# Windowed attention layers: another order on every engine, and the keys' rotated parts summed in PSUM by VectorE

## The chip, the cores and the metric

The kernel runs on one core of one Trainium2 chip, as one program of six stages in a row. The metric is device time in microseconds from start to end of the program. TensorE makes the matrix products and transposes (into PSUM), VectorE and ScalarE work on PSUM and SBUF, GpSimd on SBUF alone, and SyncE issues the DMAs. Engines run side by side and meet through semaphores; each takes its own instructions in the order in which they are written.

## The reference

Two model layers are computed on 2048 tokens of width 128. The first adds three things to its input: a causal attention, and, beside it, a stack of six layers of windowed attention with a gated feed-forward net. The change lies in that stack. Cut to what matters:

```python
def attn_layer(x, Wqkv, qs, ksc, Wo):                 # 16 heads of 64, windows of 32 tokens
    q, k, v = heads_of(x @ Wqkv)
    q = l2norm(q) * qs
    k = l2norm(k) * ksc
    q = q * cos * scale + rotate_half(q) * sin * scale
    k = k * cos * inv + rotate_half(k) * sin * inv
    return merge(local_attention(q, k, v)) @ Wo       # each window sees itself and the one before

def ffn_layer(x, g, bln, W1, b1, W2, b2):
    xn = (x - mean) / sqrt(var + 1e-05) * g + bln
    a, gate = split(xn @ W1 + b1)                     # 341 columns each
    return a * gelu(gate) @ W2 + b2

for i in range(6):
    x = attn_layer(shift_tokens(x), ...) + x
    x = ffn_layer(shift_tokens(x), ...) + x
```

## The kernel before

`windowed_layers` holds the stack. A layer is 16 tiles of 128 tokens; 4 tiles are a chunk of 512. All six layers run as one pipeline of 96 **slots**: slot n attends for tile n, and on the way projects tile n + 2, and makes scores for tile n + 1. The first four slots have no feed-forward work; then a loop of five turns of 16 slots (n from 4 to 19); then the last layer written out. The feed-forward net of the chunk that attention has just finished is spread over four slots, by f = n % 4 (slot 0 to slot 3 below). In every engine's program a function `slot` writes the order out by hand.

**TensorE** (`slot`, L890): `project` v and k of tile n + 2 as split products (L83 to L85: high and low halves of weights and tokens), wait for the exponential, transpose the probabilities (L792), project q, `values` (L837, into psD), `hats` (transposes of the normalised keys and queries of tile n + 1), transposes of the attended heads, `scores` of tile n + 1 (L813, L819, into psD again), output product (L921). `beside` places the feed-forward pieces between these: the transposes F and back B, the gate products G0 to G2, the up products U0 to U2 (L858), and the down product Y (L865). Transposes, feed-forward products and output product share the two banks of psC in strict turns: `Turns.WITH_FFN` lists the order for each f, and `take` waits until the piece two turns earlier has been copied out, by VectorE for the names in `BY_DVE`, otherwise by ScalarE.

**ScalarE** copies v out of PSUM (L950), squares k and q (L956), copies the transposed pieces (L960), makes the halo of the keys (L972), the feed-forward shift, normalising, and Gelu (L1022), the high half of the shifted tokens (`shifted_hi`, L985), and the exponential (L965). Gelu and the exponential each load a table.

**VectorE** (`slot`, L1202): row sums of the probabilities (L1147, L1150); `rotate` of the keys, cosine part and sine part from psB to t1 and t2 in SBUF (L1122, L1124); the sum of squares (L1130); `weighted` (L1155), which divides the values by the row sums and frees psD for the scores; the same three steps for the queries (from psA); then `subtract_maximum` (L1136, L1140) and the residual (L1163). With slot 0 come the statistics (L1171 to L1179) and the low half of the shifted tokens (`shifted_lo`, L1101, L1102), with slot 1, ahead of everything else, the offsets (L1183), with slot 2 the three gatings (L1190), with slot 3 the FFN output (L1199).

**GpSimd** (`finish`, L1260) handles keys and then queries of tile n + 2:

```python
nc.gpsimd.tensor_tensor(t1[:, x, :], t1[:, x, :], t2[:, x, :], ALU.add).then_inc(pchain, 1)
nc.gpsimd.tensor_scalar(ss[:, x, :], ss[:, x, :], 1e-24, None, ALU.max).then_inc(pchain, 1)
nc.gpsimd.tensor_tensor(rn[:, x, :], ss[:, x, :], m.minus_half[:, 0:H], ALU.pow).then_inc(pchain, 1)
```

and last the product of t1 with rn (L1270), which `hats` transposes in the slot after. In slot 0 it makes the reciprocal deviation of the feed-forward tokens at its end (L1292).

**SyncE** (`windows`) copies v into the window layout with ten DMAs a tile, once the values of two tiles earlier are done; the next copy of v by ScalarE waits for them.

## Time and profile before

| | us |
|---|---|
| median of 3 runs | 3749.31 (3748.22 to 3757.33) |
| profiled execution | 3757.01 |
| its span in the trace | 3755.2 |
| the windowed stack, about | 750 to 2720 |

| engine | busy in the whole span |
|---|---|
| TensorE, products | 3181.9 us (85%) |
| VectorE | 2607.6 us (69%) |
| GpSimd | 2377.5 us (63%) |
| ScalarE | 2009.8 us (54%) |

A busy share is a mean over stages that are built differently. For one stage its slots have to be looked at: what each engine does in a slot, and on what it waits.

### The profile page before, as it was taken

What the parts mean: (1) busy time and instruction counts of PE and PEld (TensorE: products, weight loads), DVE (VectorE), ACT (ScalarE), POOL (GpSimd) and SP (SyncE); (2) the same over time, 40 slices, a digit from 0 to 9 for tenths busy, and PEclk for the clock granted to TensorE, in tenths of its full rate; (3) what the DMA queues carried; (4) which work ended last, traced back from release to release, by engine and by line L of the source; (5) the groups of instructions that cost most, each with busy time, mean ns of one, the idle gap of its engine ahead of it and who ended that gap; (6) DMA issues with size and microseconds to landing.
All of it is one profiled execution on the core that took longest, in us unless ns stands there. A gap on an engine that the chain in (4) does not pass through costs nothing. (4 is left out here: it accounts for less than half of the span.)

```text
span 3755.2 us, 99957 instructions
## 1 busy us (share of the span) xinstructions
PE 3181.9 (85%) x39684; PEld 2030.4 (54%) x39684; DVE 2607.6 (69%) x3513; ACT 2009.8 (54%) x3078; POOL 2377.5 (63%) x1381
## 2 busy tenths in 40 slices
PE   5898989778888888888888888888838999999899
PEld 2444444366666666666666666666623444444377
DVE  3666766577776776777677667777555777777767
ACT  2555555445555555555555555555415666776533
POOL 3434444388877777687778777777506777777700
PEclk9999999989999999999999999999968999999999
DMA  1000000022222213222212222122100000000000
GB/s 39 8 5 5 5 7 5 31 64 75 54 63 73 54 51 86 53 55 59 76 49 56 64 72 58 52 64 53 52 3 4 3 3 3 3 3 3 3 21 28
DMA packets 87060, 137.47 MB, mean 37 GB/s; under 512 B 19761, under 2 KB 33969, under 8 KB 85809
## 3 DMA queue, kind: packets, MB, share of 16 engines
q1 hardware_dynamic: 86704, 132.31, 13.1%
q8 instruction: 275, 4.51, 0.5%
q14 instruction: 81, 0.66, 0.1%
HBM read 30.53 MB, written 1.05 MB: 8 GB/s over the span
## 5 line engine op out<-in xcount | busy, mean ns | idle before, releaser
L1265 POOL TENSOR_TENSOR b_t<-b_t 128x1024 f32<-128x1024 f32 x192 | 471.8, 2457 | 422.1 <-DVE b_ss L1130 404.4
L1268 POOL TENSOR_TENSOR b_rn<-b_ss,minus_half 128x16 f32<-128x16 f32 x192 | 563.5, 2935 | 16.0
L486 POOL TENSOR_TENSOR a_prob<-a_prob,a_scale 128x1024 f32<-128x1024 f32 (+1 forms) x192 | 278.2, 1466 | 407.3 <-DVE a_scale L537 207.2
L1270 POOL TENSOR_TENSOR b_hat<-b_t,b_rn 128x1024 f32<-128x1024 f32 x192 | 365.7, 1905 | 15.1
L1669 ACT ACTIVATE c_prob<-c_psS 128x2048 f32<-128x2048 f32 x128 | 240.4, 1878 | 215.4 <-DVE c_pairs L1779 134.9
L965 ACT ACTIVATE b_prob<-b_prob 128x1024 f32<-128x1024 f32 x96 | 101.7, 1060 | 433.6 <-DVE b_prob L1140 433.6
L792 PE MATMUL b_psC<-ident,b_hat 128*128 128x128 f32 x1536 | 239.5, 293 | 54.6 <-ACT b_hid L1022 13.3
L437 ACT ACTIVATE a_prob<-a_psS,a_nmax 128x512 f32<-128x512 f32 (+3 forms) x384 | 219.4, 580 | 118.9 <-DVE a_nmax L511 118.9
L1709 POOL TENSOR_TENSOR c_acc<-c_acc,c_pairs 128x1024 f32<-128x1024 f32 x96 | 228.2, 2377 | 82.9 <-DVE c_pairs L1779 82.9
L1550 PE MATMUL c_psS<-c_Q,c_K 64*128 64x512 f32 x1032 | 259.6, 622 | 3.8 <-ACT c_prob L1669 3.6
L1561 PE MATMUL c_psO<-c_prob,c_V 128*64 128x512 f32 x1024 | 246.3, 601 | 13.5 <-DVE c_heads L1768 13.5
L792 PEld LDWEIGHTS b_psC<-ident,b_hat 128*128 128x128 f32 x1536 | 179.7, 148 | 142.2 <-issue 38.5
L511 DVE TENSOR_REDUCE a_nmax<-a_psS 128x2 f32<-128x1024 f32 (+1 forms) x193 | 183.0, 948 | 99.0 <-PE a_psS L312 77.2
L1672 ACT ACTIVATE c_prob<-c_prob 128x2048 f32<-128x2048 f32 x128 | 244.7, 1912 | 4.1
L1136 DVE TENSOR_REDUCE b_mx<-b_psD 128x16 f32<-128x1024 f32 x96 | 117.5, 1224 | 172.5 <-PE b_psD L819 171.8
L1130 DVE TENSOR_REDUCE b_ss<-x 128x16 f32<-128x1024 f32 x192 | 231.8, 1207 | 0.0
L921 PE MATMUL b_psC<-xnT,b_wo 128*128 128x128 f32 x1536 | 208.3, 288 | 14.6 <-issue 13.6
L83 PE MATMUL b_psA<-b_w_hi,b_xs_hi 128*128 128x512 f32 x384 | 184.8, 481 | 42.3 <-DVE b_xs_lo L1102 20.6
L324 PE MATMUL a_psT<-ident,a_prob 128*128 128x128 f32 x1182 | 175.5, 283 | 35.7 <-ACT a_probT L418 27.1
L921 PEld LDWEIGHTS b_psC<-xnT,b_wo 128*128 128x128 f32 x1536 | 186.5, 197 | 35.1 <-issue 25.4
L858 PE MATMUL b_psC<-b_fxT,b_w 128*128 128x512 f32 (+1 forms) x288 | 170.8, 680 | 32.7 <-ACT b_probT L960 17.9
L1122 DVE TENSOR_TENSOR b_t<-b_psB,rot 128x1024 f32<-128x1024 f32 x96 | 117.4, 1223 | 114.2 <-ACT x L956 105.1
(241 smaller groups left out, 7911.7 us busy)
## 6 DMA issues: line engine op xcount, KB each, us to landing
b_win<-b_v SPq DMA_DIRECT2D x576, 128.0 KB
b_win<-b_v SPq DMA_DIRECT2D x384, 64.0 KB
b_w_raw<-in_b_wqkv SPq DMA_DIRECT2D x6, 1536.0 KB, 8.2
b_wo<-in_b_wo SPq DMA_DIRECT2D x6, 512.0 KB, 3.5
e_w_gu<-in_e_gate_up SPq DMA_DIRECT2D x18, 128.0 KB, 2.1
b_w<-in_b_w SPq DMA_DIRECT2D x6, 341.0 KB, 3.0
a_wb<-in_a_wqkv SPq DMA_DIRECT2D x9, 192.0 KB, 2.3
a_wa<-in_a_wqkv SPq DMA_DIRECT2D x9, 192.0 KB, 2.3
```

The lines of the kernel that those rows point to most:

```text
L486: nc.gpsimd.tensor_tensor(prob[:, i % 4, :, c * CH:c * CH + n], prob[:, i % 4, :, c * CH:c * CH + n], spread(scale[:, i % 2, c, :], 2, n), ...
L792: last = nc.tensor.transpose(dst[:, j * P:(j + 1) * P], src(j), m.ident[:, :])
L921: mm = nc.tensor.matmul(dst[:, 0:P], wo[:, hp, :], OT[:, hp, :], start=hp == 0, stop=hp == PAIRS - 1)
L1130: nc.vector.tensor_reduce(ss[:, x, :], sq[:, x, :].rearrange("p (h f) -> p h f", f=DH), AX.X, ALU.add)\
L1265: nc.gpsimd.tensor_tensor(t1[:, x, :], t1[:, x, :], t2[:, x, :], ALU.add).then_inc(pchain, 1)
L1268: nc.gpsimd.tensor_tensor(rn[:, x, :], ss[:, x, :], m.minus_half[:, 0:H], ALU.pow).then_inc(pchain, 1)
L1270: nc.gpsimd.tensor_tensor(hat[:, u, 1 - x, :].rearrange("p (hp e f) -> p e hp f", e=2, f=DH), t1[:, x, :].rearrange("p (e hp f) -> p e hp ...
L1550: last = nc.tensor.matmul(psS[:, k, e, :], K[h, keys], Q[h, b * S + qh * QW:b * S + (qh + 1) * QW], start=True, stop=True)
L1561: last = nc.tensor.matmul(psO[64 * e:64 * e + 64, :], V[:, b * TB + 2 * kp + k, 64 * e:64 * e + 64], prob[:, i % 2, k, e, :], start=kp == ...
L1669: nc.scalar.activation(prob[:, i % 2, :, :, :], psS[:, :, :, :], ACT.Tanh, scale=1.0 / SOFTCLAMP)\
L1672: nc.scalar.activation(prob[:, i % 2, :, :, :], prob[:, i % 2, :, :, :], ACT.Exp, scale=SOFTCLAMP * DH ** -0.5).then_inc(exp_done, 1)
L1709: nc.gpsimd.tensor_tensor(a, a, pairs[:, i % 2, :, :], ALU.add).then_inc(sum_done, 1)
```

## The change

Two things are done, both in `windowed_layers`.

**The keys.** VectorE makes the sine part first, into t2 in SBUF, then the cosine part in place in psB, where the keys lie, then the sum of squares, and then adds psB and t2 into t1 (`rotate_keys`, `add_keys`). Two waits on a new semaphore `turned` stand between. GpSimd's addition of the keys' parts is gone; that of the queries stays.

**The order.** GpSimd's work is cut into `power`, `add_queries`, `clamp` and `normed` and goes around the slot's border: power, sum and product of q of tile n + 1 first, then clamp and power of k, clamp of q, and product of k of tile n + 2. A tiny addition into `idle` precedes each clamp. The low half of the shifted tokens moves from VectorE to GpSimd, and the reciprocal deviation ahead of the power of k. TensorE makes the first k transposes before the values instead of after them, and the feed-forward pieces move: B to the end of slot 0, G2 and U0 behind the scores of slot 1, U2 behind those of slot 2, Y between the two head transposes of slot 3. ScalarE's evictions follow that order; normalising and the eviction of B move to the end of slot 0. VectorE's residual opens the next slot, the statistics stand ahead of the weighting, the offsets between the queries' two parts.

GpSimd in slot 0 of the last layer before: the parts t1 and t2 are added, then clamp, power and product, for k and then in the same way for q (shown), and the deviation.

```order
L1265 TENSOR_TENSOR b_t<-b_t 128x1024
L1266 TENSOR_SCALAR b_ss<-b_ss 128x16
L1268 TENSOR_TENSOR b_rn<-b_ss,minus_half 128x16
L1270 TENSOR_TENSOR b_hat<-b_t,b_rn 128x2x8x64
L1292 TENSOR_TENSOR b_rstd<-b_veps,minus_half 128x4
```

And now:

```order
L1302 TENSOR_TENSOR b_rn<-b_ss,minus_half 128x16
L1318 TENSOR_TENSOR b_xs_lo<-xaT,b_xs_hi 64x512
L1319 TENSOR_TENSOR b_xs_lo<-xaT,b_xs_hi 64x512
L1290 TENSOR_TENSOR b_t<-b_t 128x1024
L1308 TENSOR_TENSOR b_hat<-b_t,b_rn 128x2x8x64
L1296 TENSOR_TENSOR b_idle<-minus_half 128x1
L1297 TENSOR_SCALAR b_ss<-b_ss 128x16
L1348 TENSOR_TENSOR b_rstd<-b_veps,minus_half 128x4
L1302 TENSOR_TENSOR b_rn<-b_ss,minus_half 128x16
L1296 TENSOR_TENSOR b_idle<-minus_half 128x1
L1297 TENSOR_SCALAR b_ss<-b_ss 128x16
L1308 TENSOR_TENSOR b_hat<-b_t,b_rn 128x2x8x64
```

The sum of k is gone, the two 64x512 subtractions have come, the deviation stands before the power of k, and the q steps that open the slot belong to the tile before.

VectorE in the same slot before, from the keys' sine part on (b_ss is the sum of squares, xnT the weighted heads, b_mx the row maximum):

```order
L1124 TENSOR_TENSOR b_t<-b_psB,rot 128x1024
L1130 TENSOR_REDUCE b_ss<-x 128x16
L1155 TENSOR_TENSOR xnT<-b_psD,b_rr 128x2x8x64
L1122 TENSOR_TENSOR b_t<-b_psA,rot 128x1024
L1124 TENSOR_TENSOR b_t<-b_psA,rot 128x1024
L1130 TENSOR_REDUCE b_ss<-x 128x16
L1171 BN_STATS b_stats<-b_fx 128x6 x4
L1174 MEMSET b_veps 128x4
L1176 BN_AGGR b_mv<-b_stats 128x2 x4
L1179 TENSOR_TENSOR b_veps<-b_veps,b_mv 128x4
L1101 TENSOR_TENSOR b_xs_lo<-xaT,b_xs_hi 64x512
L1102 TENSOR_TENSOR b_xs_lo<-xaT,b_xs_hi 64x512
```

And now, from the sum of squares of the keys on:

```order
L1149 TENSOR_REDUCE b_ss<-x 128x16
L1143 TENSOR_TENSOR b_t<-b_psB,b_t 128x1024
L1193 BN_STATS b_stats<-b_fx 128x6 x4
L1196 MEMSET b_veps 128x4
L1198 BN_AGGR b_mv<-b_stats 128x2 x4
L1201 TENSOR_TENSOR b_veps<-b_veps,b_mv 128x4
L1174 TENSOR_TENSOR xnT<-b_psD,b_rr 128x2x8x64
L1149 TENSOR_REDUCE b_ss<-x 128x16
L1120 TENSOR_TENSOR b_t<-b_psA,rot 128x1024
L1205 SCALAR_TENSOR_TENSOR b_shift<-b_mv,b_rstd 128x4
L1123 TENSOR_TENSOR b_t<-b_psA,rot 128x1024
L1155 TENSOR_REDUCE b_mx<-b_psD 128x16
```

The subtractions into b_xs_lo are gone, statistics and weighting have changed places with the queries' steps, and the offsets b_shift stand inside the slot.

TensorE in slot 1 of the last layer before, from the back transposes B on:

```order
L792 MATMUL b_psC<-ident,b_fx 128x128 x4
L832 MATMUL b_psD<-identb 128x1
L837 MATMUL b_psD<-b_win,b_probT 32x64 x64
L858 MATMUL b_psC<-b_fxT,b_w 128x512
L792 MATMUL b_psC<-ident,b_hat 128x128 x8
L858 MATMUL b_psC<-b_fxT,b_w 128x512
L792 MATMUL b_psC<-ident,b_hat 128x128 x8
L858 MATMUL b_psC<-b_fxT,b_w 85x512
L792 MATMUL b_psC<-ident,xnT 128x128 x8
L813 MATMUL b_psD<-band,identb 128x512 x2
L819 MATMUL b_psD<-b_KT,b_QT 32x64 x64
L921 MATMUL b_psC<-xnT,b_wo 128x128 x8
```

And now, from the first gate product on (B has moved to the slot before):

```order
L854 MATMUL b_psC<-b_fxT,b_w 128x512
L793 MATMUL b_psC<-ident,b_hat 128x128 x4
L828 MATMUL b_psD<-identb 128x1
L833 MATMUL b_psD<-b_win,b_probT 32x64 x64
L793 MATMUL b_psC<-ident,b_hat 128x128 x4
L854 MATMUL b_psC<-b_fxT,b_w 128x512
L793 MATMUL b_psC<-ident,b_hat 128x128 x8
L793 MATMUL b_psC<-ident,xnT 128x128 x8
L809 MATMUL b_psD<-band,identb 128x512 x2
L815 MATMUL b_psD<-b_KT,b_QT 32x64 x64
L854 MATMUL b_psC<-b_fxT,b_w 85x512
L922 MATMUL b_psC<-xnT,b_wo 128x128 x8
```

The values (from b_win) have a k transpose on either side, and the third gate product follows the scores.

The diff, cut to its core:

```diff
-    WITH_FFN = ("p0 p1 F k0 k1 q0 q1 o0 o1 w".split(), "p0 p1 B G0 k0 k1 G1 q0 q1 G2 o0 o1 w".split(),
+    WITH_FFN = ("p0 p1 F k0 k1 q0 q1 o0 o1 w B".split(), "p0 p1 G0 k0 k1 G1 q0 q1 o0 o1 G2 w U0".split(),
...
+                if f == 0:
+                    normed_in(region, layer, n)
+                if f == 1:
+                    gate_up(region, layer, n, 0, 1)
                 if scores_next:
...
+                    hats(region, layer, n, "k", 0)
+                if f == 2:
+                    gate_up(region, layer, n, 1, 0)
+                if attend:
+                    values(region, layer, n)
+                if scores_next:
+                    hats(region, layer, n, "k", 1)
+                if f == 1:
+                    gate_up(region, layer, n, 1, 1)
+                if scores_next:
+                    hats(region, layer, n, "q", 0)
+                    hats(region, layer, n, "q", 1)
+                if attend:
+                    heads(region, layer, n, 0)
+                if f == 3:
+                    down(region, layer, n)
+                if attend:
+                    heads(region, layer, n, 1)
                 if scores_next:
                     scores(region, layer, n)
+                if f == 1:
+                    gate_up(region, layer, n, 2, 1)
+                if attend:
+                    project_out(region, layer, n)
+                if f == 0:
+                    normed_back(region, layer, n)
+                if f == 1:
+                    gate_up(region, layer, n, 0, 0)
+                if f == 2:
+                    gate_up(region, layer, n, 2, 0)
+
...
                 if attend:
                     for g in range(2):
                         out(region, layer, n, f"p{g}", probT[:, 4 * g:4 * g + 4, :])
+                if f == 0:
+                    ffn_tokens(region, layer, n)
...
+                if shifted and n % 4 == 2:
+                    shifted_hi(region, layer, n // 4 + 2)
+                if attend:
+                    for g in range(2):
+                        out(region, layer, n, f"o{g}", OT[:, 4 * g:4 * g + 4, :])
+                if f == 0:
+                    ffn_normalise(layer, n)
+                if f == 1:
                     gelu(region, layer, n, 2)
...
+                if f == 0:
+                    ffn_back(region, layer, n)
...
+                nc.vector.tensor_tensor(t2[:, 0, :].rearrange("p (h c f) -> p h c f", c=2, f=DH // 2),
+                                        src[:, :, ::-1, :], sin, ALU.mult).then_inc(turned, 1)
+                dve.wait_ge(turned, steps + 1)
+                nc.vector.tensor_tensor(psB[:, :].rearrange("p (h f) -> p h f", f=DH),
+                                        psB[:, :].rearrange("p (h f) -> p h f", f=DH), cos, ALU.mult).then_inc(turned, 1)
+
+            def add_keys(layer, n):
+                dve.wait_ge(turned, START + 2 * (tile(layer, n) - START) + 2)
+                nc.vector.tensor_tensor(t1[:, 0, :], psB[:, :], t2[:, 0, :], ALU.add).then_inc(rot_done, 1)
...
+                if 0 < n <= NT or n > 0 and region == "body":
+                    residual(region, layer, n - 1)
+                if f == 2:
+                    gated(region, layer, n - 1, 0)
+                if f == 3:
+                    gated(region, layer, n - 1, 2)
...
+                if f == 0:
+                    ffn_statistics(region, layer, n)
+                if f == 2:
+                    gated(region, layer, n, 1)
...
+                    rotate_queries(layer, n + 2, "cos")
+                if f == 0:
+                    ffn_offsets(layer, n)
+                if f == 3:
+                    ffn_out(region, layer, n)
+                if project_next:
+                    rotate_queries(layer, n + 2, "sin")
...
+            def clamp(layer, n, what):
+
+                x = "kq".index(what)
+                pool.wait_ge(ss_done, START + 2 * (tile(layer, n) - START) + x + 1)
+                nc.gpsimd.tensor_tensor(idle[:, :], m.minus_half[:, 0:1], m.minus_half[:, 0:1], ALU.add)
+                nc.gpsimd.tensor_scalar(ss[:, x, :], ss[:, x, :], 1e-24, None, ALU.max).then_inc(pchain, 1)
...
+                if scores_next:
+                    power(layer, n + 1, "q", count)
+                if shifted and n % 4 == 0:
+                    shifted_lo(layer, n // 4 + 1, count + 1)
+                if scores_next:
+                    add_queries(layer, n + 1)
+                    normed(layer, n + 1, "q", count + 2)
                 if project_next:
+                    clamp(layer, n + 2, "k")
+                if f == 0:
+                    pool.wait_ge(fstat_done, chunk(layer, n // 4 - 1) + 1)
+                    nc.gpsimd.tensor_tensor(rstd[:, :], veps[:, :], m.minus_half[:, 0:T4], ALU.pow).then_inc(frstd_done, 1)
+                if project_next:
+                    power(layer, n + 2, "k", count + 3)
+                    clamp(layer, n + 2, "q")
+                    normed(layer, n + 2, "k", count + 4)
```

## Rows read from the trace of the kernel before

**Rows 1.** Windows (us; busy PE, PEld, DVE, ACT, POOL; clock): slots 2, 3, 0, 1; turn.
```profile
1215.04:1233.92 18.88, 16.93 (x332) 12.76 (x333) 14.28 (x16) 8.80 (x14) 13.63 (x9) 1.00 0.19 46
1233.92:1252.79 18.87, 16.71 (x332) 12.52 (x333) 12.87 (x14) 9.81 (x15) 15.79 (x9) 1.00 0.26 69
1252.79:1274.33 21.54, 19.25 (x357) 15.72 (x357) 18.54 (x25) 10.19 (x16) 17.22 (x11) 1.00 0.20 51
1274.33:1296.32 21.99, 14.52 (x308) 10.02 (x308) 12.28 (x13) 15.19 (x23) 16.46 (x11) 0.92 0.19 50
1167.27:1194.35 27.08, 18.33 (x337) 15.10 (x338) 18.53 (x24) 10.54 (x16) 17.54 (x10) 0.87 0.40 122
```

**Rows 2.** Timeline of VectorE (start, length, engine, line): fifth and last maximum.
```profile
845.66 1.22 DVE L1136 TENSOR_REDUCE b_mx<-b_psD 128x16 f32<-128x1024 f32 x1 [0.60 <-PE b_psD L819]
...
2707.83 1.22 DVE L1136 TENSOR_REDUCE b_mx<-b_psD 128x16 f32<-128x1024 f32 x1 [5.23 <-PE b_psD L819]
```

**Rows 3.** Timeline of VectorE in slots 0 and 1 of that chunk.
```profile
1252.79 1.22 DVE L1136 TENSOR_REDUCE b_mx<-b_psD 128x16 f32<-128x1024 f32 x1 [2.91 <-PE b_psD L819]
1254.13 1.22 DVE L1140 TENSOR_TENSOR b_prob<-b_psD,b_mx 128x1024 f32<-128x1024 f32 x1
...
1266.57 1.21 DVE L1130 TENSOR_REDUCE b_ss<-x 128x16 f32<-128x1024 f32 x1
1267.70 0.86 DVE L1171 BATCH_NORM_STATS2 b_stats<-b_fx 128x6 f32<-128x128 f32 x4
...
1269.11 2.38 DVE L1101 TENSOR_TENSOR b_xs_lo<-xaT,b_xs_hi 64x512 fp32r<-64x512 f32 x1
...
1281.09 0.16 DVE L1183 SCALAR_TENSOR_TENSOR b_shift<-b_mv,b_rstd 128x4 f32<-128x4 f32 x1 [4.00 <-POOL b_rstd L1292]
```

**Rows 4.** Timeline of TensorE in the same chunk.
```profile
1245.03 2.84 PE L865 MATMUL b_psC<-b_hid,b_w 128*128 128x512 f32 x6 [0.20 <-ACT b_QT L960]
...
1252.61 2.05 PE L921 MATMUL b_psC<-xnT,b_wo 128*128 128x128 f32 x16
1254.42 0.48 PE L83 MATMUL b_psA<-b_w_hi,b_xs_hi 128*128 128x512 f32 x1
...
1257.26 1.03 PE L792 MATMUL b_psC<-ident,b_prob 128*128 128x128 f32 x8
1258.05 0.48 PE L83 MATMUL b_psA<-b_w_hi,b_xs_hi 128*128 128x512 f32 x1
...
1260.88 1.49 PE L837 MATMUL b_psD<-b_win,b_probT 64*32 64x64 f32 x128
1262.29 0.66 PE L792 MATMUL b_psC<-ident,b_fxT 128*128 128x128 f32 x4
...
1266.82 0.59 PE L813 MATMUL b_psD<-band,identb 128*128 128x512 bf16 x2
...
1287.13 1.13 PE L858 MATMUL b_psC<-b_fxT,b_w 128*128 128x512 f32 x2
```

**Rows 5.** Groups of instructions (count | busy us, mean ns | idle before), 850 to 2700 us.
```profile
L1268 POOL TENSOR_TENSOR b_rn<-b_ss,minus_half 128x16 f32<-128x16 f32 x181 | 531.3, 2935 | 15.1
L1265 POOL TENSOR_TENSOR b_t<-b_t 128x1024 f32<-128x1024 f32 x181 | 445.6, 2462 | 394.1 <-DVE b_ss L1130 376.7 <-PE b_psC L792 12.3 <-PE b_psC L858 5.1
L1270 POOL TENSOR_TENSOR b_hat<-b_t,b_rn 128x1024 f32<-128x1024 f32 x181 | 344.8, 1905 | 14.2
...
L1122 DVE TENSOR_TENSOR b_t<-b_psB,rot 128x1024 f32<-128x1024 f32 x90 | 110.0, 1223 | 101.0 <-ACT x L956 91.8 <-POOL rot L1279 6.3 <-POOL b_hat L1270 2.2
...
L960 ACT ACTIVATE b_probT<-b_psC 128x512 f32<-128x512 f32 x182 | 98.5, 600 | 0.7 <-PE b_psC L792 0.7
...
L956 ACT ACTIVATE x<-b_psB 128x1024 f32<-128x1024 f32 x90 | 92.0, 1023 | 13.3 <-PE b_psB L85 12.3
...
L1022 ACT ACT_TABLE_LOAD x23 | 29.5, 1283 | 0.4
```

**Rows 6.** Waits (us in total, times, longest), 850 to 2700 us.
```profile
PE b_psD L819 <- issue: 25.7, 19, 1.8
```

More of the change, by code:

```diff
@@ L926, in _ @@
                     project(0, n, what)
-            hats("first", 0, -1)
+            for what in "kq":
+                for g in range(2):
+                    hats("first", 0, -1, what, g)
             scores("first", 0, -1)
@@ L934, in _ @@
             final = LAYERS - 1
-            for n in range(4, NT):
-                slot("last", final, n, project_next=n + 2 < NT, scores_next=n + 1 < NT)
-            for n in range(NT, NT + 4):
-                for place in "pQvkq":
-                    beside("last", final, n, place)
+            for n in range(4, NT + 4):
+                slot("last", final, n, project_next=n + 2 < NT, scores_next=n + 1 < NT, attend=n < NT)
         @block.scalar
@@ L1062, in slot @@
                     halo(region, layer, n)
-                if attend:
-                    for g in range(2):
-                        out(region, layer, n, f"o{g}", OT[:, 4 * g:4 * g + 4, :])
-                if shifted and f == 3:
-                    shifted_hi(region, layer, n // 4 + 2)
+                if f == 0:
+                    ffn_back(region, layer, n)
                 if scores_next:
@@ L1160, in residual @@
             def residual(region, layer, n):
-                dve.wait_ge(tr_ps, turns.number(region, layer, n, "w", "all"))
+                entering = n == 3 and region != "first"
+                dve.wait_ge(tr_ps, turns.entering(region, layer, "all") if entering
+                            else turns.number(region, layer, n, "w", "all"))
+                bank = 1 if entering else turns.bank(region, n, "w")
                 c = slice(at(n) + 1, at(n) + 1 + P)
-                nc.vector.tensor_tensor(m.xb[:, c], m.xa[:, c], psC[:, turns.bank(region, n, "w"), 0:P], ALU.add)\
+                nc.vector.tensor_tensor(m.xb[:, c], m.xa[:, c], psC[:, bank, 0:P], ALU.add)\
                     .then_inc(tr_dve, 1)
@@ L1196, in ffn_out @@
                 dve.wait_ge(tr_ps, turns.number(region, layer, n, "Y", "all"))
-                dve.wait_ge(xs_upper, chunk(layer, c) + 2 - c % 2)
+                dve.wait_ge(xs_ready, chunk(layer, c) + 2 - c % 2)
                 a = fat(c) + 1
@@ L1247, in _ @@
+                add_keys(0, n)
+                norms(0, n, "q")
+                rotate_queries(0, n, "cos")
+                rotate_queries(0, n, "sin")
             subtract_maximum("first", 0, 0)
             for n in range(4):
-                slot("first", 0, n, ffn=False, shifted=n > 0)
+                slot("first", 0, n, ffn=False)
             with dve.Fori(0, LAYERS - 1) as layer:
@@ L1288, in slot @@
                 if 7 <= n < 15 and region == "body":
                     table(layer + 1, n - 7)
-                if ffn and n % 4 == 0:
-                    pool.wait_ge(fstat_done, chunk(layer, n // 4 - 1) + 1)
-                    nc.gpsimd.tensor_tensor(rstd[:, :], veps[:, :], m.minus_half[:, 0:T4], ALU.pow).then_inc(frstd_done, 1)
-            for n in range(2):
-                for what in "kq":
-                    finish(0, n, what)
-            for n in range(4):
-                slot("first", 0, n, ffn=False)
+            for c in range(2):
+                shifted_lo(0, c, START)
@@ L1299, in _ @@
+            clamp(0, 0, "k")
+            power(0, 0, "k", START + 1)
+            clamp(0, 0, "q")
+            normed(0, 0, "k", START + 2)
+            for n in range(-1, 4):
+                slot("first", 0, n, ffn=False, shifted=False)
             with pool.Fori(0, LAYERS - 1) as layer:
@@ L1303, in _ @@
             for n in range(4, NT + 4):
-                slot("last", final, n, project_next=n + 2 < NT)
+                slot("last", final, n, project_next=n + 2 < NT, scores_next=n + 1 < NT, shifted=n < 12)
 def second_norm(nc, m, d):
```

235 lines of the change are left out of this document (101 added, 134 removed).

## The prediction

> **What bounds the kernel now.** First I cut the trace into stretches, one per slot. A slot is the work on one tile of 128 tokens, and I cut it where VectorE starts the row maximum of the scores (line 1136). Four slots make a chunk, since the feed-forward part of a chunk of 512 tokens is spread over them; I call them slot 0 to slot 3, by n % 4. [rows 1] shows slots 2, 3, 0, 1 of one chunk: 18.88, 18.87, 21.54 and 21.99 us. No engine fills them: of the chunk's 81.28 us TensorE is busy for 67.4, GpSimd for 63.1, VectorE for 58.0. So it is an order of waits that sets the pace. Slots 2 and 3 are nearly full of matmuls (16.93 and 16.71 us); slots 0 and 1 are the slack ones.
>
> Where the slack sits is seen on VectorE. In slot 0 it goes from the statistics straight to the low half of the shifted tokens (lines 1101, 1102), 5.22 us back to back from 1269.11 to the maximum at 1274.33 [rows 1, 3], while the scores lie finished. In slot 1 it stands 4.00 us at the FFN offsets, until GpSimd has made the reciprocal deviation (line 1183 [rows 3]), with the next row sums, keys and weighting queued behind.
>
> How much is there to win per chunk: from the fifth maximum (845.66) to the last (2707.83) there are 91 slots [rows 2], 1862.17 us, so 81.85 us per chunk. The slot in which the layer loop turns takes 27.08 instead of 21.54 [rows 1]; four such turns are 22 us, 1.0 us per chunk, which the change leaves alone. The chunk without turns is 80.85 us, and 91 slots are 22.75 chunks.
>
> **The change part by part.** I lay each slot of the new order out by hand, with start-to-start durations of the trace. TensorE [rows 4]: output product 1.81 (1252.61 to 1254.42), projections of v and k 2.84, probability transposes and q projection together about 2.3 (1257.26, 1258.05, then six products of the length of v's), values 1.5, four transposes 0.5, scores 2.05 (0.5 for the band, 1.55 for products like those of the values), a gate or up product 1.1, the down product 2.75. VectorE [rows 3]: a 128x1024 step starts 1.13 after the one before (1266.57 to 1267.70), 1.34 where it waits for its own predecessor (1252.79 to 1254.13), statistics 1.4. ScalarE [rows 5]: a PSUM square 0.95 to 1.02, a transposed copy 0.5 to 0.6, a table load 1.28, exponential and value copy like a square. Time zero of each slot is the end of the previous scores.
>
> The **keys**: sine part 1.13, cosine part in place in PSUM 1.34 (a new wait on `turned`, with the sum of squares and the weighting queued behind it), sum of squares 1.13, the new sum 1.13, in all 4.73 where before there were 3.4. No row shows VectorE writing PSUM. The nearest rows are its PSUM-reading products, 1.22 us (line 1122, [rows 5]). I take that length, because the new sum also has one operand in PSUM and one in SBUF; the low bound is the same 1.22 (no 1024-element step in [rows 3] is shorter), the high bound two passes, 2.4.
>
> **GpSimd** loses the key sum, 2.46 a slot, and gains the subtraction of line 1101, once a chunk: two pieces of 512 columns, between half of line 1265's 2.46 and the whole of it each, so 2.5 to 4.9; I take 2.8. It also gains the tiny `idle` adds, some 0.1 each (estimate). Per slot that is two powers 5.9, two products 3.8, one sum 2.5, two clamps about 0.8 (estimate): 13.0, and in slot 0 17 with the shift and the deviation [rows 5]. Its last chain, from the sum of squares of q to the finished q (clamp, key product, power, sum, product), is 0.4 + 1.9 + 3.0 + 2.5 + 1.9 = 9.7. It ends in the next slot about 5 us after VectorE's subtraction, 3 to 8 us before TensorE asks for it, in slot 0 too (5.0 with the shift, wanted 8.35 after the subtraction). So GpSimd stays off the path.
>
> **Slot 3**: output product to 1.85, third up product 2.95, v and k 5.8, probabilities and q 8.1. ScalarE's square of k ends at 7.0, so the keys run 7.05 to 11.8; meanwhile k, values and q run to 12.15. Weighting to 13.0, first heads 13.6, down product 16.3, second heads 16.85, scores 18.95. VectorE's FFN output (after the down product) fits before the scores end.
>
> **Slot 0**: v and k to 4.7, q 7.0; the shift copies and the probability copies hold the FFN transposes until 7.85; k, values, q to 12.35. Keys 5.95 to 10.65, statistics 12.1, weighting 13.25, heads 14.35, scores 16.45. The 5.22 us of subtraction are gone from VectorE. The deviation is made while VectorE weights, so the offsets have nothing to wait for but the port (below).
>
> **Slot 1**: output product 1.85, the back transposes 2.45, v and k 5.3, q 7.6, first gate 8.75. Normalising and its eviction now stand ahead of the exponential on ScalarE, with the exponential and the next value copy queued behind; it still ends by 4.6, before TensorE asks at 5.3. Then ScalarE's table load (to 10.05) and the first Gelu (10.7) hold the second k transposes until 10.9; second gate 12.6; the second Gelu holds the last q transposes until 14.0; heads 15.4, scores 17.5.
>
> **Slot 2**: third gate 1.1, output product 2.95, first up 4.05, v and k 6.9, q 9.2, k 9.7, second up 10.8, values 12.35. The square of k ends only at 8.1, so keys 8.15 to 12.85, second gating 13.6, weighting 14.75, heads 16.1, scores 18.2. VectorE's q steps end there too: here both engines are the bound.
>
> Sum: 18.95 + 16.45 + 17.5 + 18.2 = 71.1 us per chunk. The ledger knows no stalls of TensorE without a releaser. They are in the trace: 25.7 us before the scores' products alone in the 90 slots [rows 6], 0.29 a slot. The values' products are of the same kind and count; I take 0.65 a slot for all kinds, 2.6 a chunk (estimate). That makes 73.7, against 80.85. Gain 7.15 x 22.75 = 163 us. The profiled execution took 3757.0 us (span 3755.2), 7.7 above the median of 3749.3; 3757.0 - 163 = 3594, less 7.7 gives **3586 us**. The four first slots and the start and end of the stage I leave as they are.
>
> Window copies on SP's queue start when the values end, and the next value copy waits for them. In the ledger that leaves 10.2 us at the shortest (slot 0 to slot 1). No row here shows how much they need, so up to 1 us a chunk (23 us) stays in the range.
>
> **A rule against it.** In [rows 3] the 64x512 subtraction on VectorE, both inputs in SBUF, takes 2.38 us, while steps of twice the columns with a PSUM input take 1.22 [rows 3, 5]: it was held up while GpSimd worked. The Trainium skill, SBUF — State Buffer, section "SBUF: two separate sides", says that a VectorE instruction with two SBUF inputs and a GpSimd instruction exclude each other for a whole instruction; the trace agrees with it. By that rule the new sum, with one input in PSUM, is free of it. But the FFN offsets (two SBUF inputs) now stand between VectorE's q steps, where GpSimd is in the power for k, and no longer in GpSimd's pause.
>
> **Rivals.** (a) The held offsets. They stand at 15.5 in slot 0; GpSimd's power, 13.2 to 16.2, and then its clamp and product of 0.3 + 1.9 could go first, to 18.4. The maximum comes at 19.7 instead of 16.7, and the exponential ends 1.6 after TensorE wants it: 1.6 x 22.75 = 36 us, **3622**. Against it: one free moment between two GpSimd instructions is enough, and up to 16.2 the delay is covered.
>
> (b) The in-place product reads and writes the same PSUM bank and takes two passes. It lies on the path in slots 0, 2 and 3: 3 x 1.14 x 22.75 = 78 us, **3664**. Nothing in the trace speaks for or against.
>
> (c) Fewer stalls: shorter idle stretches, and TensorE never at its lower clock (granted clock 0.92 in slot 1 against 1.00 in the others [rows 1]). Without the 2.6: **3527**.
>
> (d) No change: both new PSUM steps take two passes, 3 x 2.28 x 22.75 = 156 us: **3742**.
>
> (e) Slower, on the other side: the PSUM round trip of the keys (write, wait, read back) is expensive, three passes for each of the two steps, 3.4 us. Then 3 x 4.56 x 22.75 = 311 us, **3897**. It decides from about 2.3 us a step, where (d) stands. Against it: reading PSUM costs the same 1.22 as the other steps [rows 5].
>
> **How the numbers follow.** A measurement tells about 0.3% (11 us) from no change. Chances: forecast 3586 0.55; (a) 0.09; (b) 0.11; (c) 0.13; (d) 0.05; (e) 0.07. The range reaches from (c) to (b), 3530 to 3670, and leaves out (d), (e) and the ends, just under 0.2. Faster 0.88, same 0.05, slower 0.07.
>
> **What would show it.** The starts of the maxima: slots of about 17.1, 18.2, 18.9 and 19.6 us for 0 to 3 with the stalls. VectorE's new cosine and sum steps at 1.22 us. No idle time of VectorE at the offsets, and no TensorE wait for q from GpSimd. The forecast is wrong if GpSimd's q comes later than TensorE asks, if the PSUM steps are longer, or if the order of Gelu copies and transposes in slot 1 costs more than my ledger gives (each further microsecond a chunk is 23 us).

## The result and the profile after

The changed kernel takes 3591.07 us (median of four runs, 3585.88 to 3595.47), beside 3753.32 us (3748.22 to 3769.51) for the kernel before on the same chip: a ratio of 0.956, with a 95% interval of 0.9527 to 0.9593. The forecast was 3586. The profiled execution took 3592.22 us, its span 3590.4.

The two ends of the stage stand in VectorE's timeline of the changed kernel (start, length, engine, line), as in [rows 2]; the row maximum is now line 1155:

```profile
846.92 1.22 DVE L1155 TENSOR_REDUCE b_mx<-b_psD 128x16 f32<-128x1024 f32 x1
...
2540.49 1.22 DVE L1155 TENSOR_REDUCE b_mx<-b_psD 128x16 f32<-128x1024 f32 x1 [5.95 <-PE b_psD L815]
```

The 91 slots take 1693.57 us instead of 1862.17, so 168.6 us came off here and all but nothing elsewhere (forecast: 163). Windows of the kernel before over these slots (us, busy time of TensorE, its weight loads, VectorE, ScalarE, GpSimd, granted clock, DMA share, GB/s):

```profile
845.66:2707.83 1862.17, 1562.92 (x30150) 1180.91 (x30149) 1330.16 (x1490) 1012.71 (x1536) 1425.54 (x789) 0.95 0.23 61
```

The same window of the changed kernel, and under it slots 0, 1, 2, 3 of a chunk, cut at the maxima as in [rows 1]:

```profile
846.92:2540.49 1693.57, 1477.57 (x30148) 1150.37 (x30148) 1321.45 (x1535) 1023.14 (x1536) 1264.69 (x921) 0.99 0.26 68
...
1224.85:1241.59 16.74, 14.45 (x331) 12.02 (x332) 14.68 (x24) 10.91 (x18) 12.01 (x12) 1.00 0.21 56
1241.59:1259.10 17.51, 16.25 (x334) 12.70 (x334) 13.33 (x14) 12.51 (x19) 16.46 (x13) 1.00 0.25 64
1259.10:1278.70 19.60, 16.66 (x332) 12.67 (x333) 14.81 (x15) 12.20 (x18) 13.93 (x11) 1.00 0.18 48
1278.70:1297.07 18.37, 16.81 (x334) 12.77 (x334) 14.85 (x16) 8.79 (x13) 13.84 (x11) 1.00 0.32 82
```

Read TensorE's two numbers in the stage rows. It ran the same products, and the part of the stage in which it did nothing fell from 299.3 us (1862.17 - 1562.92) to 216.0, by 83.3. But its busy time fell too, by 85.4. The clock column gives the larger part of it: 0.95 before, 0.99 after. As an estimate, 0.05 of 1562.92 us is 78 and 0.01 of 1477.57 is 15, so some 63 us are the clock (the column has two digits, so this is rough); what made the other 22 is not shown. Slot 1, which ran at 0.92 [rows 1], a mean of the full level (2.4 GHz) and the lower one (1.2 GHz), runs at 1.00.

The pieces that the prediction priced, first in VectorE's timeline of that slot 0 (to be held against [rows 3]):

```profile
1230.91 1.23 DVE L1135 TENSOR_TENSOR b_t<-b_psB,rot 128x1024 f32<-128x1024 f32 x1 [0.50 <-ACT x L956]
1232.17 1.23 DVE L1138 TENSOR_TENSOR b_psB<-b_psB,rot 128x1024 f32<-128x1024 f32 x1
1233.32 1.21 DVE L1149 TENSOR_REDUCE b_ss<-x 128x16 f32<-128x1024 f32 x1
1234.44 1.21 DVE L1143 TENSOR_TENSOR b_t<-b_psB,b_t 128x1024 f32<-128x1024 f32 x1
1235.57 0.86 DVE L1193 BATCH_NORM_STATS2 b_stats<-b_fx 128x6 f32<-128x128 f32 x4
...
1240.38 0.15 DVE L1205 SCALAR_TENSOR_TENSOR b_shift<-b_mv,b_rstd 128x4 f32<-128x4 f32 x1
1240.45 1.22 DVE L1123 TENSOR_TENSOR b_t<-b_psA,rot 128x1024 f32<-128x1024 f32 x1
1241.59 1.21 DVE L1155 TENSOR_REDUCE b_mx<-b_psD 128x16 f32<-128x1024 f32 x1
```

The product in place in PSUM (line 1138) takes 1.23 us, one pass; the whole key step takes 1235.57 - 1230.91 = 4.66 us. The offsets (line 1205) wait for nothing, and from the sine part (line 1123) VectorE goes straight to the maximum. GpSimd's groups between 850 and 2540 us (count | busy us, mean ns | idle before, releaser):

```profile
L1302 POOL TENSOR_TENSOR b_rn<-b_ss,minus_half 128x16 f32<-128x16 f32 x180 | 526.5, 2925 | 5.6
...
L1296 POOL TENSOR_TENSOR b_idle<-minus_half 128x1 f32<-128x1 f32 x180 | 34.7, 193 | 348.1 <-DVE b_ss L1149 348.1
...
L1319 POOL TENSOR_TENSOR b_xs_lo<-xaT,b_xs_hi 64x512 fp32r<-64x512 f32 x22 | 28.3, 1288 | 1.3
L1318 POOL TENSOR_TENSOR b_xs_lo<-xaT,b_xs_hi 64x512 fp32r<-64x512 f32 x22 | 25.7, 1170 | 3.4 <-POOL b_rn L1302 3.1 <-issue 0.2
```

The subtraction costs GpSimd 2.46 us a chunk, and GpSimd still stands idle for 348 us. Last, TensorE's waits between 850 and 2500 us (total, times, longest):

```profile
PE b_psD L833 <- issue: 45.3, 31, 2.2
PE b_psC L793 <- DVE xnT L1174: 29.8, 24, 1.3
PE b_psD L815 <- issue: 26.1, 22, 1.8
PE b_psC L793 <- DVE b_hid L1212: 19.9, 17, 1.3
```

Before, in the same stretch, TensorE waited for `b_prob` (the exponential) and `b_fx` (the normalised tokens), and VectorE for the deviation:

```profile
PE b_psC L792 <- ACT b_prob L965: 49.2, 17, 4.4
PE b_psC L792 <- ACT b_fx L1009: 30.7, 20, 2.2
DVE b_shift L1183 <- POOL b_rstd L1292: 71.9, 20, 4.0
```

All three are gone. Summed over the 91 slots, TensorE's waits for ScalarE fell from 184.8 to 63.4 us, those for VectorE rose from 20.5 to 51.4, and the idle time without a releaser rose from 91.6 to 99.9.

### The profile page after: what moved, and what is told of

Read it like the earlier page. It is cut to its first block and busy times, and to the rows that moved or that the text cites. A ratio compares the mean times of both kernels' runs of the same rounds, so it can differ in the third digit from the quotient of the medians.

```text
span 3590.4 us, 100471 instructions
## 1 busy us (share of the span) xinstructions
PE 3098.7 (86%) x39684; PEld 2001.3 (56%) x39684; DVE 2603.6 (73%) x3561; ACT 2020.5 (56%) x3078; POOL 2212.4 (62%) x1526
## 5 line engine op out<-in xcount | busy, mean ns | idle before, releaser
L793 PE MATMUL b_psC<-ident,b_hat 128*128 128x128 f32 x1536 | 234.9, 284 | 51.4 <-DVE b_hid L1212 19.9
L1296 POOL TENSOR_TENSOR b_idle<-minus_half 128x1 f32<-128x1 f32 x192 | 37.0, 193 | 365.6 <-DVE b_ss L1149 365.6
L793 PEld LDWEIGHTS b_psC<-ident,b_hat 128*128 128x128 f32 x1536 | 172.3, 142 | 119.0 <-ACT b_KT L960 31.5
L1290 POOL TENSOR_TENSOR b_t<-b_t 128x1024 f32<-128x1024 f32 x96 | 229.2, 2388 | 2.2 <-POOL b_xs_lo L1319 0.9
L83 PE MATMUL b_psA<-b_w_hi,b_xs_hi 128*128 128x512 f32 x384 | 183.4, 478 | 46.8 <-POOL b_xs_lo L1319 21.4
L922 PE MATMUL b_psC<-xnT,b_wo 128*128 128x128 f32 x1536 | 199.9, 283 | 11.3 <-issue 10.4
L1847 DVE TENSOR_TENSOR c_pairs<-c_prob 128x1024 f32<-128x1024 f32 x96 | 193.2, 2012 | 0.0
```

The lines of the kernel that those rows point to most:

```text
L793: last = nc.tensor.transpose(dst[:, j * P:(j + 1) * P], src(j), m.ident[:, :])
L922: mm = nc.tensor.matmul(dst[:, 0:P], wo[:, hp, :], OT[:, hp, :], start=hp == 0, stop=hp == PAIRS - 1)
L1290: nc.gpsimd.tensor_tensor(t1[:, 1, :], t1[:, 1, :], t2[:, 1, :], ALU.add).then_inc(pchain, 1)
```

## Experiments

Each has a median over four runs; its ratio is to the kernel before, run on the same chip. "The new order" is the changed kernel's.

| kernel | us | ratio, 95% interval |
|---|---|---|
| changed kernel | 3591.1 | 0.956 (0.9527 to 0.9593) |
| 1 new order, GpSimd sums the keys | 3570.1 | 0.9509 (0.9476 to 0.9542) |
| 2 old order, keys in PSUM | 3728.9 | 0.992 (0.9888 to 0.9952) |
| 3 shift on VectorE | 3618.2 | 0.9634 (0.9607 to 0.9662) |
| 4 values first | 3615.1 | 0.9614 (0.9585 to 0.9644) |
| 5 offsets back in slot 1 | 3665.5 | 0.9755 (0.9735 to 0.9776) |
| 6 one more VectorE step | 3677.0 | 0.9778 (0.9762 to 0.9794) |
| 7 one more power on GpSimd | 3599.5 | 0.9576 (0.956 to 0.9592) |
| 8 as 1, earlier shift copies | 3559.8 | 0.9469 (0.9449 to 0.949) |
| 9 keys' sum left out | 3560.9 | 0.9476 (0.946 to 0.9492) |
| 10 keys' sum out of SBUF | 3593.6 | 0.9564 (0.9537 to 0.959) |
| 11 as 8, later loop turn | 3564.2 | 0.9487 (0.9468 to 0.9506) |
| 12 as 8, 140 products ahead | 3565.7 | 0.949 (0.9462 to 0.9517) |

### The two halves of the change: runs 1 and 2

Run 1 keeps the order and gives GpSimd the keys' sum again.

```
-  psB = psB * cos          (VectorE, in place, after a wait on `turned`)
-  t1[0] = psB + t2[0]      (VectorE, behind the sum of squares)
+  t1[0] = psB * cos        (VectorE)
+  t1[0] = t1[0] + t2[0]    (GpSimd, behind its power for k)
```

> The changed kernel with one part undone: the cosine part of the keys goes to SBUF again and GpSimd adds the two parts, after its power for k; the new order stays. Theory 1 (VectorE's longer key step stands on the path in slots 0, 2 and 3, GpSimd has room): VectorE's key step falls from 4.73 to 3.4 us, 3 x 1.33 x 22.75 = 91 us are won, about 3500. Rival (the new order only works because GpSimd was relieved): GpSimd has 2.46 more a slot, in slot 0 some 19.5 us of work in a slot of 17.5; TensorE then waits for the finished keys or queries, and the time stays at 3590 or goes up by as much as 2 x 22.75 = 46 us, 3637, or more where the other slots don't give it back.

Run 2 is the kernel before with the opposite edit: VectorE's product in place and its sum behind the sum of squares, GpSimd without its key sum.

> The kernel before with the other part alone: old order of all engines, but the keys' cosine part in place in PSUM and the sum by VectorE. Theory 1 (the gain comes from the order): GpSimd's 2.46 us less can shorten the 4.00 us wait at the FFN offsets at most, -56 us, and VectorE's 1.33 more stands against it in slots 2 and 3 at most, +61 us: 3690 to 3815. Rival (GpSimd's load was what held the old order): 3650 or less.

The order alone gives 4.9%. The keys in PSUM give 0.8% in the old order and nothing in the new one, where the version with GpSimd's sum is 21 us shorter (the intervals of the ratios overlap a little; its 91 slots took 1666.98 us, 26.6 less). So the second half of the change is no part of the gain. In run 1 TensorE's waits for VectorE fall from 51.4 to 0.8 us over the 91 slots and 15.0 us of waits for GpSimd are new, but the time doesn't fall by the 91 us that theory 1 had: that theory is off by a factor of four. The rival (GpSimd too full) is wrong on the time, though TensorE does begin to wait for GpSimd. Run 2 falls in the range of "the gain comes from the order".

### Is VectorE's key step on the path? Runs 6 and 9

```
 6:  t2[0] = psB * sin
+    t1[0] = psB * cos      (nobody reads it)
     psB = psB * cos
 9:  t2[0] = psB * sin
-    psB = psB * cos
-    t1[0] = psB + t2[0]
+    t1[0] = psB * cos
```

> The changed kernel with one more product of 1.13 us in VectorE's key step of every slot (the cosine part, also written to SBUF, where nobody reads it). Theory 1, the prediction's (VectorE's key step lies on the path in slots 0, 2 and 3): 3 x 1.13 x 22.75 = 77 us, 3668. Theory 2, after the run in which GpSimd summed the keys and only 21 us came off for 1.33 us less a slot (TensorE's own work is the bound in most of a slot, VectorE in a part): 0.23 x 1.13 x 91 = 24 us if it is as flat upward as downward, 3615, and more, up to 3668, where the step uses up what slack there is. All slots: 103 us, 3694.

> The changed kernel without the keys' sum: the cosine part goes to SBUF and is taken for the whole key (the sine part is computed and left out); GpSimd's work is unchanged. VectorE's key step falls by 1.33 us a slot as in the run in which GpSimd summed the keys, but GpSimd doesn't get the 2.46 us for it. Theory 1 (TensorE's own work is the bound of the new order, VectorE held it only for the 51 us of its waits on VectorE): -20 to -50 us, 3540 to 3570. Theory 2, the prediction's (the key step is on the path in three slots of four, and only GpSimd's extra load ate the gain in that other run): -77 to -91 us, 3500 to 3514.

Longer by 1.13 us, 103 us in 91 slots, costs 86 us; shorter by 1.33 us gives only 30, with GpSimd's work as it was (run 9 leaves the sine part out of the keys, so it is good for its time alone). The waits of TensorE show why. In run 6, and under them the window of its 91 slots:

```profile
PE b_psC L793 <- DVE xnT L1176: 62.0, 41, 2.3
PE b_psD L833 <- issue: 45.1, 30, 2.2
PE b_psC L793 <- DVE b_hid L1214: 40.5, 21, 2.3
```

```profile
855.69:2628.48 1772.79, 1505.79 (x30148) 1169.71 (x30149) 1414.48 (x1624) 1025.67 (x1536) 1263.99 (x920) 0.96 0.24 64
```

The two waits for VectorE have doubled, from 49.7 to 102.5 us. But not all of the 86 us is waiting: of the 79.2 us by which the 91 slots grew, 28.2 are busy time of the same products (1505.79 against 1477.57), at a granted clock of 0.96 instead of 0.99. In run 9 of the two waits a single one of 0.8 us is left: once TensorE does not wait for VectorE, a shorter VectorE gives nothing more. The new order stands near the point where both engines end together: upward the step costs most of its length, part of it through the clock, and downward it gives a third of what the prediction's three slots would (30 of 91 us).

### In place in PSUM, or out of SBUF: run 10

```
-  psB = psB * cos;    t1[0] = psB + t2[0]
+  t1[0] = psB * cos;  t1[0] = t1[0] + t2[0]      (both VectorE)
```

> The changed kernel with the keys' cosine part in SBUF instead of in place in PSUM, and the sum by VectorE with both inputs in SBUF. By the rule on SBUF's two sides (Trainium skill, SBUF — State Buffer, section on the two sides) the sum must wait for GpSimd's power for k that starts beside it. Theory 1 (held): the sum takes 2.4 us or more instead of 1.22, a gain of at most 0.2 us from the dropped wait on the step's own predecessor; +1.0 to 1.5 us a slot, by the run with one more VectorE step 76 to 114 us, 3667 to 3705. Rival (not held): the sum at 1.22 us, 3575 to 3591.

No change, 3593.6. VectorE's and GpSimd's timelines of one slot of run 10 show how:

```profile
1056.95 1.22 DVE L1141 TENSOR_TENSOR b_t<-b_t 128x1024 f32<-128x1024 f32 x1
```

```profile
1057.11 1.11 POOL L1294 TENSOR_TENSOR b_idle<-minus_half 128x1 f32<-128x1 f32 x1 [3.48 <-DVE b_ss L1147]
```

VectorE's sum with both inputs in SBUF came first and was not held; GpSimd's `idle` add, which takes 0.19 us in the changed kernel, took 1.11 (0.65 on the mean of this run), and it is GpSimd that had time to spare. The Trainium skill's rule (SBUF — State Buffer, "SBUF: two separate sides") is that the two exclude each other and that the one that starts first goes first. The trace agrees: the sum started at 1056.95, the add at 1057.11, and the add ended 0.05 us after the sum. Theory 1 would have needed GpSimd to start first.

### Pieces of the order: runs 3, 4, 5

Run 3 puts the subtraction back on VectorE, behind `rotate_queries(layer, n + 2, "sin")` in slot 0.

```
-  shifted_lo(layer, n // 4 + 1, count + 1)     (GpSimd, behind the power for q)
+  shifted_lo(layer, n // 4 + 1)                (VectorE, ahead of the maximum)
```

> The changed kernel with the low half of the shifted tokens back on VectorE, between the sine part of q and the row maximum of slot 0. Theory 1 (the subtraction is held up by GpSimd as in the kernel before, 2.38 us a piece, and lies on the path): 4.8 to 5.2 us once a chunk, +109 to +118 us, about 3705. Rival (the pieces find GpSimd between two instructions, 0.7 us each): +1.4 x 22.75 = 32 us, 3623. Second rival (TensorE's scores end later than VectorE's q steps, so it is hidden): 3591.

27 us, near the rival's 32, though VectorE was held. Its timeline in run 3, and GpSimd's:

```profile
1088.30 1.94 DVE L1101 TENSOR_TENSOR b_xs_lo<-xaT,b_xs_hi 64x512 fp32r<-64x512 f32 x1
1090.25 0.69 DVE L1102 TENSOR_TENSOR b_xs_lo<-xaT,b_xs_hi 64x512 fp32r<-64x512 f32 x1
```

```profile
1087.79 1.90 POOL L1319 TENSOR_TENSOR b_hat<-b_t,b_rn 128x1024 f32<-128x1024 f32 x1
1089.65 3.38 POOL L1313 TENSOR_TENSOR b_rn<-b_ss,minus_half 128x16 f32<-128x16 f32 x1
```

The first piece waits until GpSimd's product ends at 1089.69; the second goes through in 0.69 us while GpSimd's next power is stretched to 3.38 from 2.90. So mostly one piece alone is held, 3.0 us for both on the mean where it was 4.5 before (5.2 in the chunk of [rows 3]); slot 0 grows by 2.3 us on the mean of the slots without a loop turn, and slot 1 gives 0.75 of it back.

Run 4:

```
+  values(region, layer, n)
   hats(region, layer, n, "k", 0)
   (f == 2: second up product)
-  values(region, layer, n)
```

> The changed kernel with TensorE's value products ahead of the first k transposes again, instead of between the first and the second. Theory 1 (the values cover the copy of the first transposed k, so that the next transposes find their PSUM bank empty): 0.5 to 0.7 us a slot, 91 slots, +45 to +64 us, 3636 to 3655. Rival (the copies were hidden behind VectorE in any case): 3591, no change. Of the stalls without a releaser: if they belong to a place in TensorE's stream of instructions, they stand after the same number of products, then mostly inside other products than the values'; if they belong to the value products, they stay at these.

24 us, in the direction of theory 1 and at half of its size, with intervals that overlap a little. Its mechanism doesn't show: over the 91 slots, 25.2 us longer, TensorE's waits for ScalarE's copies are 61.3 us against 63.4. Of the 25.2 us 21.1 are busy time of TensorE (granted clock 0.98 against 0.99) and 4.1 idle time. Why the values are better placed behind the first k transposes stays open.

Run 5 moves one chain back, on four engines:

```
   GpSimd:   deviation     ahead of the power for k   -> end of slot 0
   VectorE:  offsets       between q's steps, slot 0  -> head of slot 1
   ScalarE:  normalise     behind the heads, slot 0   -> behind the probabilities, slot 1
   TensorE:  back transposes  end of slot 0           -> behind the q projection, slot 1
```

> The changed kernel with one piece of its order undone: GpSimd's deviation at the end of its slot 0 again, VectorE's offsets at the head of slot 1, ScalarE's normalising between the probability copies and the square of q, the back transposes after the q projection. Theory 1 (that wait was a large share of the gain, and TensorE's lower clock in slot 1 came from it): VectorE stands 3 to 4 us at the offsets again, slot 1 grows from 18.2 to about 22 us with a granted clock near 0.92 in it; +68 to +91 us, 3660 to 3680. Rival (in the new order GpSimd is done early enough or TensorE has other work): under +23 us, below 3614.

74 us, the size that theory 1 had, but not through the wait that it named. Windows of its slots 0 and 1:

```profile
1238.59:1255.25 16.66, 14.38 (x330) 11.96 (x331) 14.61 (x24) 10.30 (x16) 11.85 (x10) 1.00 0.20 50
1255.25:1276.44 21.19, 18.01 (x334) 13.20 (x334) 13.51 (x16) 13.23 (x20) 16.24 (x14) 0.92 0.20 51
```

Slot 0 is unchanged and slot 1 is back at 21.19 us and a clock of 0.92. Of the 3.68 us over the changed kernel's slot 1, 1.76 are the same 334 products running longer (18.01 against 16.25): the wait is paid twice, once as a wait and once through the clock. That is also how a large part of the change's own gain came to be busy time.

Who waits is seen in GpSimd's and VectorE's timelines of that slot, and in TensorE's waits between 850 and 2600 us:

```profile
1256.08 1.03 POOL L1355 TENSOR_TENSOR b_rstd<-b_veps,minus_half 128x4 f32<-128x4 f32 x1
```

```profile
1257.92 0.15 DVE L1203 SCALAR_TENSOR_TENSOR b_shift<-b_mv,b_rstd 128x4 f32<-128x4 f32 x1
```

```profile
PE b_psC L793 <- ACT b_fx L1008: 42.2, 23, 3.2
PE b_psC L854 <- ACT b_fxT L1015: 21.3, 20, 1.4
```

VectorE doesn't stand at the offsets: the deviation is done at 1257.11, before VectorE comes to them at 1257.92, and in all 23 chunks of the 91 slots it is done 0.8 us or more ahead. It is TensorE that stands, 63.5 us in all, for ScalarE's normalised tokens (line 1008) and for the copy of the back transposes (line 1015). So run 5 prices the late place of normalising and back transposes. The 4.00 us at the offsets of the kernel before did not come back with the deviation at its old place, so it was the rest of the new order that took them away; no run shows which piece.

Put back one at a time, the three pieces of runs 3, 4 and 5 cost 27, 24 and 74 us, 125 together beside the 162 of the whole change. The way in which GpSimd's q steps go behind the slot's border was not tried alone.

### Has GpSimd room? Run 7

```
   power(q):
+  spare = ss ** -0.5
   rn = ss ** -0.5
```

> The changed kernel with GpSimd's power for q done twice (the first result goes to a spare tile): 2.93 us more a slot. Theory 1 (GpSimd's q is ready 3 to 8 us before TensorE asks): no change in slots 1 to 3, at most 1 us in slot 0, 3591 to 3614. Rival (GpSimd stands on the path): up to 2.93 x 91 = 267 us, 3858; TensorE would be seen to wait for GpSimd's finished keys and queries.

No change that can be told (8 us, overlapping intervals). In GpSimd's waits the room is seen being used up, 346.0 us in the changed kernel and here:

```profile
POOL b_idle L1297 <- DVE b_ss L1150: 95.3, 75, 6.1
```

### A better version, and the stalls without a releaser: runs 8, 11, 12

```
 8 (on run 1), ScalarE in slot 0:
+    ffn_shift(region, layer, n)
     square(layer, n + 2, "k")
-    ffn_shift(region, layer, n)
```

> The order of the changed kernel with the keys summed by GpSimd, and in slot 0 ScalarE's shift copies for the feed-forward part ahead of the square of k instead of behind it. Theory (TensorE's feed-forward transposes wait 0.72 us in slot 0, since the probability copies that free their PSUM bank stand behind the shift copies): -0.5 to -0.7 us in slot 0, -11 to -16 us, about 3556. Rival (the square of k comes 0.8 us later, VectorE's keys with it, and these end last): 0 to +18 us, 3570 to 3588.

At 3559.8 us run 8 beats the changed kernel by some 31 us. Whether it beats run 1 is open: the intervals overlap and the 91 slots differ by 1.6 us (1665.34).

In run 8 the largest cause of TensorE's idle time that is left is "issue", 100.6 of 179.6 us in the 91 slots. In run 4 the stalls came after nearly the same counts of products as in the changed kernel, which spoke for a place in the stream. Runs 11 and 12 leave the order of run 8 and move its code:

```
11:  for n in 4..19 of the layer loop, TensorE:
-      v, k projections; probability transposes; rest of the slot
+      rest of slot n; v, k projections and probability transposes of slot n + 1
12:  ahead of the stage's first projection, TensorE, once:
+      140 x matmul(psD[0:32, 0:64], ident, ident)
```

> The order with GpSimd's key sum and the earlier shift copies (3560 us), the same instructions in the same order on every engine; only the place where TensorE's layer loop turns is moved, from the head of a slot to behind the probability transposes, 20 products later. Theory 1 (the stalls without a releaser stand every 497 products after the loop's turn, and cost 1 to 2 us because that place falls into the 128 short products of the values or the scores): the places now fall behind the values and the scores, among transposes and projections; the 78 us of stalls before values and scores go by half or more, 3500 to 3530. Rival (TensorE gets its instructions late at whatever place): the stalls move to other products, and the time stays at 3560.

> The order with GpSimd's key sum and the earlier shift copies (3560 us), with 140 short products more on TensorE ahead of the stage's first projection, once, in a stretch in which TensorE waits some 20 us anyway; nobody reads them. In the run with the later loop turn the stalls without a releaser had stayed at the same operations, so they don't count from the turn. Theory 1 (they stand at fixed places of TensorE's code, some 497 products apart, counted from the start): every place now lies 140 products earlier in the slots, in projections and transposes instead of near the ends of values and scores; the 78 us of stalls before values and scores fall by half or more, 3500 to 3530. Rival (they belong to the values and scores as such, which ask for short products faster than they are delivered): they stay where they are, 3560.

TensorE's timelines in one layer, the rows with a wait for "issue". Run 8:

```profile
1206.80 0.31 PE L833 MATMUL b_psD<-b_win,b_probT 64*32 64x64 f32 x6 [1.37 <-issue]
...
1262.91 0.34 PE L833 MATMUL b_psD<-b_win,b_probT 64*32 64x64 f32 x13 [1.44 <-issue]
1268.78 0.65 PE L815 MATMUL b_psD<-b_KT,b_QT 64*32 64x64 f32 x39 [0.79 <-issue]
```

Run 11:

```profile
1205.26 0.31 PE L833 MATMUL b_psD<-b_win,b_probT 64*32 64x64 f32 x5 [1.27 <-issue]
1259.46 0.33 PE L833 MATMUL b_psD<-b_win,b_probT 64*32 64x64 f32 x12 [1.12 <-issue]
1265.60 0.63 PE L815 MATMUL b_psD<-b_KT,b_QT 64*32 64x64 f32 x37 [1.05 <-issue]
```

Run 12:

```profile
1191.14 0.38 PE L815 MATMUL b_psD<-b_KT,b_QT 64*32 64x64 f32 x18 [1.60 <-issue]
1219.52 0.68 PE L833 MATMUL b_psD<-b_win,b_probT 64*32 64x64 f32 x30 [1.94 <-issue]
1240.86 0.76 PE L793 MATMUL b_psC<-ident,b_hat 128*128 128x128 f32 x5 [1.12 <-issue]
```

In run 11 the stalls stay at the same operations to within three products (x6, x13, x39 against x5, x12, x37 left), though the loop turns 20 products later: they don't count from the turn. Of run 8's 64 stalls over 0.6 us (loop turns left out), run 11 has 57 within six products of the same product, run 12 with its 140 products ahead none. So theory 1 of run 12 holds on the place: it is a place of the code. It fails on the size: between 850 and 2500 us the waits before values and scores fall only from 75.9 to 57.6 us and those before the output product from 13.9 to 1.8, while 19.5 us are new at projections and transposes (lines 793 and 85). The window of its 91 slots:

```profile
861.80:2516.30 1654.50, 1492.45 (x30148) 1158.93 (x30148) 1225.26 (x1444) 1021.88 (x1536) 1483.47 (x1014) 0.98 0.26 69
```

They take 10.8 us less than run 8's 1665.34, 8 of it stalls. That the whole time stays is the price of the added products: the fifth maximum comes at 861.80 instead of 846.31, 15.5 us later. The stretch ahead of the stage's first projection was not free, as the expectation had it.

## Why the prediction was right

**The sum.** Gain 163 forecast, 168.6 found. By slots (the four turning ones left out), forecast and mean found: slot 0 17.1 and 17.6, slot 1 18.2 and 18.2, slot 2 18.9 and 18.2, slot 3 19.6 and 19.2. The gain lies where the ledger had it, four microseconds each in slots 0 and 1, and about nothing in the other two together.

**Slot 1** came out as the ledger had it, and the wait at the offsets is gone. But the prediction read the slot's slack off that wait, and run 5 has slot 1 at 21.4 us on the mean (18.2 in the changed kernel, 22.2 before) without it. What the slot hangs on is TensorE's wait for the normalised tokens and their back transposes, 74 us in run 5. The ledger had this too (normalised by 4.6, wanted at 5.3), so its slot came out right. The ledger didn't say that a large part of such a gain is the clock, by the estimate above some 63 of the 168.6 us. It took its durations from rows at full clock and so assumed silently that slot 1's 0.92 would go. It went, but in a kernel where it stays that would have been an error of up to some 60 us.

**Slot 0**: the 5.22 us were counted as gone, with the new key step against them; slot 0 fell by 4.0. Run 3 prices the subtraction alone at 27 us, 1.2 us a chunk: in the new order it would have been held for less.

**The keys**: 4.73 forecast, 4.66 found; 1.22 for the in-place product, 1.23 found. That the step stands on the path in slots 0, 2 and 3 holds in part: longer by 1.13 us it costs 86 us where the three slots make 77, clock included (run 6), and shorter by 1.33 us it gives 30 of 91 (run 9). By the ledger the order alone would have come to about 3500; run 1 measured 3570. So TensorE ends nearly as late as VectorE where the ledger had VectorE as the bound.

**GpSimd**: 2.8 taken for the subtraction, 2.46 found; 0.1 for the `idle` adds, 0.19 found. It is off the path, as said: TensorE never waits for it in the 91 slots, and run 7 shows the room.

**The stalls** are the term that was mis-sized: 0.65 us a slot taken, found 99.9 us over the 91 slots, of them 14.1 at the four loop turns, so 0.94 a slot without these. The trace of the kernel before had already 91.6 us of them; the prediction looked at one row of it. The total held because the ledger without stalls was too long by about as much (71.1 a chunk by hand, 69.4 found when stalls and turns are taken off). Two errors cancelled here, and that was luck.

**The loop turns** were left alone at 5.5 us above a slot 0; it was 7.3, some 7 us in all.

**The rivals.** (b), (d) and (e) fall with line 1138's 1.23 us and line 1143's 1.21, (a) with the offsets' 0.15 us in all 23 chunks. (c) was right that idle stretches would grow shorter and the clock rise, and wrong that the stalls without a releaser would be fewer. The hold behind (a) is real, but not beside the power. In runs 1, 5, 9 and 11 the offsets sometimes met GpSimd's 128x1024 sum or product and were held each time until that ended, up to 2.2 us, as in run 1:

```profile
1077.75 1.75 DVE L1199 SCALAR_TENSOR_TENSOR b_shift<-b_mv,b_rstd 128x4 f32<-128x4 f32 x1
```

```profile
1077.13 2.35 POOL L1286 TENSOR_TENSOR b_t<-b_t 128x1024 f32<-128x1024 f32 x1
```

Beside a running power (128x16, 2.9 us) they took 0.15 us in every case of these traces. So a hold through the whole of GpSimd's power, on which (a) was worked out, is not what these traces show. The window copies delayed one value copy, by 1.5 us.

## What to carry to other kernels

A wait can cost more than its length where TensorE stands still in it: in run 5's slot 1 the granted clock was 0.92, and 1.76 of the 3.68 us lost were products running longer. So price such a wait from a slot in which it stands, and try first to move a chain of small instructions (here normalising and the back transposes) ahead into a slot with slack. When a piece of an order is put back, look at who waits then, and not at the time alone: run 5 had the time that was expected, and another engine waited. When a change has two halves, run each alone: here the order carried the gain, and the second half gave nothing in it. A step that costs most of its length when it grows need not give it back when it shrinks, once another engine ends at nearly the same moment.

## What the runs showed of the hardware

TensorE stalls for 1 to 2 us at fixed places of its code, mostly in the short products of values and scores. From one stall of run 8 to the next there are about 124 products or a multiple of it (372, 497, 870), the neighbourhood of the loop's turn left out; in run 12 they fell on other operations. The Trainium skill (Runtime: NRT & Kernel Launch, "Instruction fetch mechanics") says that engines load their code in blocks of 256 instructions and that crossing a block is mostly hidden. With a product and its weight load counted as two instructions, 124 products are near such a block. That the stalls are these crossings is only argued. If they are, mostly hidden is not what these rows show: in the changed kernel the stalls are 99.9 of 1693.57 us, 14.1 of it at the loop's turns.
